# Sequence half of a two-stage image kernel: skip term moved to VectorE, second normalising to GpSimd, third B/C tap to ScalarE and GpSimd, new order on every engine

## The edit

- The two diagonal products per sequence leave `mix`. In `gate`, VectorE does D*xs + y into the PSUM bank with two operations of 128x256 per pair, and then multiplies with the gate as before. Each head's product in `mix` now starts its own accumulation.
- The second normalising (`norm` on VectorE, four operations) becomes `norm_h` on GpSimd, two operations over the whole tile.
- The B/C convolution has its second tap from ScalarE (`second_tap(x, 2)`) and added on GpSimd (`add_tap(x, 2)`), as the x parts have, in place of a VectorE operation.
- In `decays`, the two products of a chunk come first and then the two mask products.
- PSUM banks, waits and the orders on all engines are new. ScalarE's pass has three table loads (before five). A few constants are made on other engines.

```diff
-        UT, HT, F1 = 0, 2, 4
-        X_BANK, BC_BANK, Z_BANK = (5, 2), 6, (0, 5)
-        CB, XT_BANK, D_BANK, Y_BANK = 4, (3, 5), (0, 2, 0, 2), (1, 3)
-        SS, OUT, F2 = 1, 4, 4
+        UT, HT, F1 = 5, 5, 0
+        X_BANK, BC_BANK, Z_BANK = (2, 1), 3, (1, 2)
+        CB, XT_BANK, D_BANK, Y_BANK = 6, (4, 2), (0, 0, 4, 4), (3, 4)
+        SS, OUT, F2 = 6, 5, 3
...
+            def norm_h(x):
+                pool.tensor_tensor(hc[:, :, :], z2[:, :, :], mv2[:, :, 0:1].to_broadcast([P, 4, P]),
+                                   ALU.subtract).then_inc(hc_p, 1)
+                pool.wait_ge(r2_p, x.n + 1)
+                pool.wait_ge(hc_p, x.n + 1)
+                pool.tensor_tensor(hn[:, :, :], hc[:, :, :], r2[:, :].unsqueeze(2).to_broadcast([P, 4, P]),
+                                   ALU.mult).then_inc(hn_p, 1)
...
                 pe.wait_ge(rz_d, x.n + 1)
                 pe.wait_ge(l4_p, x.n + 1)
                 if g == 0:
+                    held(pe.wait_ge, conv_d[1], x.n * 2 + 4, 2 * QUADS)
+                if g == 1:
+                    pe.wait_ge(e_a[0], x.n + 1)
+                if g == 2:
+                    held(pe.wait_ge, z2_d, x.n, QUADS)
+                    pe.wait_ge(dtx_d[0], x.n + 1)
+                if g == 3:
                     pe.wait_ge(e_a[2], x.n + 1)
-                if g == 1:
-                    pe.wait_ge(e_a[3], x.n + 1)
-                if g == 2:
-                    held(pe.wait_ge, rsv_d, x.n, QUADS)
-                if g == 3:
-                    held(pe.wait_ge, conv_d[1], x.n * 2 + 4, 2 * QUADS)
                 for half in range(2):
-                    dst = four(ps[:, D_BANK[g] + half, :])
-                    pe.matmul(dst, l4[:, g, :], rz[:, 4 * half:4 * half + 4, :], start=True, stop=False)
-                    mm = pe.matmul(dst, ident_b[:, :], mask_b[:, :].unsqueeze(1).to_broadcast([P, 4, P]),
-                                   start=False, stop=True)
+                    pe.matmul(four(ps[:, D_BANK[g] + half, :]), l4[:, g, :], rz[:, 4 * half:4 * half + 4, :],
+                              start=True, stop=False)
+                for half in range(2):
+                    mm = pe.matmul(four(ps[:, D_BANK[g] + half, :]), ident_b[:, :],
+                                   mask_b[:, :].unsqueeze(1).to_broadcast([P, 4, P]), start=False, stop=True)
                 mm.then_inc(d_mm[g], 1)
 
             def mix(x, g):
                 pe.wait_ge(m_d[g], x.n + 1)
                 pe.wait_ge(dtx_d[g // 2], x.n + 1)
                 if g == 2:
-                    pe.wait_ge(e_a[1], x.n + 1)
+                    pe.wait_ge(e_a[3], x.n + 1)
                 bank, at = Y_BANK[g // 2], (g % 2) * DINNER
-                for j in range(2):
-                    pe.matmul(ps[:, bank, at + j * P:at + (j + 1) * P], diag[:, j, :], xs[:, x.s, j, g, :],
-                              start=(g % 2 == 0 and j == 0), stop=False)
                 for h in range(HEADS):
                     j, low = h // 4, HEADDIM * (h % 4)
                     mm = pe.matmul(ps[low:low + HEADDIM, bank, at + j * P:at + (j + 1) * P],
                                    dtx[:, g // 2, at + HEADDIM * h:at + HEADDIM * (h + 1)],
-                                   mmat[:, g, h * P:(h + 1) * P], start=False, stop=(g % 2 == 1 and h >= 4))
+                                   mmat[:, g, h * P:(h + 1) * P], start=True, stop=True)
                 mm.then_inc(y_mm[g], 1)
...
-                act.wait_ge(px_mm[j], x.n + 1)
-                act.activation(tap1[:, j], four(ps[:, X_BANK[j], :]), ACT.Identity, scale=conv_w[:, j, 2:3]).then_inc(tap1_a[j], 1)
+                act.wait_ge(px_mm[j] if j < 2 else pb_mm, x.n + 1)
+                act.activation(tap1[:, j], four(ps[:, X_BANK[j] if j < 2 else BC_BANK, :]), ACT.Identity, scale=conv_w[:, j, 2:3]).then_inc(tap1_a[j], 1)
...
-                first = 2 if j < 2 else 1
-                if k == first:
+                if k == 2:
                     dve.wait_ge(tap_a[j], x.n + 1)
-                    if j < 2:
-                        dve.wait_ge(tap1_a[j], x.n + 1)
+                    dve.wait_ge(tap1_a[j], x.n + 1)
...
                 for j in range(2):
+                    y = ps[:, Y_BANK[pair], :].rearrange("p (g j n) -> p g j n", g=2, j=2)[:, :, j, :]
+                    dve.wait_ge(xs_a[j], x.n + 1)
+                    ins = dve.scalar_tensor_tensor(out=y, in0=xs[:, x.s, j, 2 * pair:2 * pair + 2, :], scalar=dcol[:, j:j + 1],
+                                                   in1=y, op0=ALU.mult, op1=ALU.add)
+                ins.then_inc(skip_d[pair], 1)
+                for j in range(2):
                     dve.wait_ge(zs_a[j], x.n + 1)
+                dve.wait_ge(skip_d[pair], x.n + 1)
...
-            def norm(x):
-                dve.wait_ge(mv2_d, x.n + 1)
-                dve.wait_ge(r2_p, x.n + 1)
-                for g in range(4):
-                    ins = dve.tensor_scalar(hn[:, g, :], z2[:, g, :], mv2[:, g, 0:1], r2[:, g:g + 1],
-                                            ALU.subtract, ALU.mult)
-                ins.then_inc(hn_d, 1)
```

More of the change, by code:

```diff
@@ L646, in sequence_block @@
         zin, zres, outb = (sb(n, [P, 2, 4, P]) for n in ("zin", "zres", "outb"))
-        zresb, uc, u, z2, z2b, hn = (sb(n, [P, 4, P]) for n in ("zresb", "uc", "u", "z2", "z2b", "hn"))
+        zresb, uc, u, z2, z2b, hc, hn = (sb(n, [P, 4, P]) for n in ("zresb", "uc", "u", "z2", "z2b", "hc", "hn"))
         ut, ht, gl = (sb(n, [P, 4 * P]) for n in ("ut", "ht", "gl"))
         acc = sb("acc", [P, 3, 4, P])
-        tap1 = sb("tap1", [P, 2, 4, P])
+        tap1 = sb("tap1", [P, 3, 4, P])
         xs = sb("xs", [P, 2, 2, 4, P])
@@ L690, in sequence_block @@
         tap_a, tap1_a, xs_a, zs_a, e_a, sq_a = (
-            sems("tap_a", 3), sems("tap1_a", 2), sems("xs_a", 2), sems("zs_a", 2), sems("e_a", 4), sems("sq_a", 2))
+            sems("tap_a", 3), sems("tap1_a", 3), sems("xs_a", 2), sems("zs_a", 2), sems("e_a", 4), sems("sq_a", 2))
         st1_d, mv1_d, v_d, vu_d, vr_d, vx_d, dt_d, dta_d, hi4_d, q_d, rz_d = (
             sem(n) for n in ("st1_d", "mv1_d", "v_d", "vu_d", "vr_d", "vx_d", "dt_d", "dta_d", "hi4_d", "q_d", "rz_d"))
[L695 to L701, removed]
+        rsv_d, z2_d, st2_d, mv2_d, fin_d = (
+            sem(n) for n in ("rsv_d", "z2_d", "st2_d", "mv2_d", "fin_d"))
+        conv_d, dtx_d, m_d, gate_d, skip_d = (
+            sems("conv_d", 3), sems("dtx_d", 2), sems("m_d", 4), sems("gate_d", 2), sems("skip_d", 2))
+        r1a_p, r1_p, uc_p, u_p, l4_p, ry_p, zresb_p, r2a_p, r2_p, z2b_p, hc_p, hn_p = (
+            sem(n) for n in ("r1a_p", "r1_p", "uc_p", "u_p", "l4_p", "ry_p", "zresb_p", "r2a_p", "r2_p", "z2b_p", "hc_p", "hn_p"))
+        add_p, sqs_p = sems("add_p", 3), sems("sqs_p", 2)
         def col(src):
@@ L816, in body @@
                 if c:
+                    add_ffb(c)
                     root_y(c)
@@ L819, in body @@
                     root(p, r1, mv1, mv1_d, r1a_p, r1_p)
+                if c:
+                    add_fc2b(c)
+                    root(c, r2, mv2, mv2_d, r2a_p, r2_p)
+                    norm_h(c)
+                if p:
                     norm_u(p)
                 if a_:
+                    add_tap(a_, 2)
                     add_tap(a_, 0)
-                if c:
-                    root(c, r2, mv2, mv2_d, r2a_p, r2_p)
-                if a_:
                     add_tap(a_, 1)
-                if c:
-                    add_fc2b(c)
                 if b:
-                    add_ffb(b)
+                    add_squares(b, 0)
                     add_squares(b, 1)
-                    add_squares(b, 0)
             pipeline(pool, QUADS, body)
@@ L846, in _ @@
             pe.wait_ge(wc_ready, 2)
-            pe.wait_ge(const_p, 2)
-            pe.wait_ge(const_d, 4)
+            pe.wait_ge(const_p, 1)
+            pe.wait_ge(const_d, 3)
             pe.wait_ge(const_a, 2)
@@ L870, in project_z @@
                 if j == 0:
-                    held(pe.wait_ge, e_a[0], x.n, QUADS)
+                    held(pe.wait_ge, e_a[1], x.n, QUADS)
+                    pe.wait_ge(conv_d[1], x.n * 2 + 2)
                 if j == 1:
@@ L957, in turn_h @@
             def turn_h(x):
-                pe.wait_ge(hn_d, x.n + 1)
+                pe.wait_ge(hn_p, x.n + 1)
+                held(pe.wait_ge, e_a[3], x.n + 2, QUADS)
                 for g in range(4):
@@ L968, in ffn2 @@
                 pe.wait_ge(gl_a, x.n + 1)
+                held(pe.wait_ge, gate_d[0], x.n + 2, QUADS)
                 for g in range(4):
@@ L974, in body @@
                 p, a_, b, c = at(0), at(1), at(2), at(3)
+                if b:
+                    turn_x(b, 0)
                 if a_:
@@ L977, in body @@
                 if b:
+                    turn_x(b, 1)
+                if a_:
+                    project_dt(a_)
+                if b:
+                    decays(b, 0)
+                    decays(b, 2)
                     cross(b)
```

(132 more changed lines are left out.)

43 lines of the change are left out of this document (12 added, 31 removed).

## The computation

```python
u = layernorm(z, ln1)
z_gate, xBC, dt = split(u @ in_proj_w.T)              # 256, 384, 8
xc = silu(causal_conv(xBC, conv_w, 4 taps) + conv_b)  # xs 256, B 64, C 64
dt = softplus(dt + dt_bias);  A = -exp(A_log)
h = h * exp(dt * A) + (dt * xs) * B                   # per head, step by step
y = (h . C) + D_param * xs                            # D_param * xs is the skip term
yg = y * silu(z_gate)
yn = yg * rsqrt(mean(yg ** 2) + 1e-5) * ssm_norm_w
z = z + (yn @ out_proj_w.T) @ ff.T + ff_b
h = layernorm(z, ln2)                                 # the second normalising
out = z + gelu(h @ fc1.T + fc1_b) @ fc2.T + fc2_b
```

## The kernel as it stood

| what | before |
|---|---|
| time, median of 3 | 4763.44 us |
| profiled execution, its own time / its span | 4766.68 us / 4764.9 us |
| TensorE busy (matmul) | 4554.8 us, 96% |
| VectorE busy | 3660.8 us, 77% |
| ScalarE busy | 3139.4 us, 66% |
| GpSimd busy | 1843.1 us, 39% |
| GpSimd add of a tap, 128x508 (L773) | 256 times, 1274 ns |
| GpSimd add of the bias, 128x512 (L809) | 46 times in 3000 to 4000 us, 1277 ns |

### Its profile

How to read it: one execution, slowest core, us unless ns; L and a number is a source line. 1 busy time by engine, 2 the same in 40 slices (tenths; PEclk the granted TensorE clock), 3 DMA queues, 4 the chain that set the end, 5 groups by cost and what they waited for, 6 DMA issues and landing times.

```text
span 4764.9 us, 97955 instructions
## 1 busy us (share of the span) xinstructions
PE 4554.8 (96%) x33735; PEld 3332.8 (70%) x33735; DVE 3660.8 (77%) x9341; ACT 3139.4 (66%) x4388; POOL 1843.1 (39%) x2082
## 2 busy tenths in 40 slices
PE   7999899989998999599999999999999999999998
PEld 4788578857885787366666666666666666666665
DVE  4556555655565466599999999999999999999997
ACT  4211421152115211599999999999999999999997
POOL 0011001100110011356565656565565656565654
PEclk9999999999999999799999999999999999999999
DMA  2022201220122022111111111111111111111110
GB/s 81 7 67 71 71 15 62 70 69 15 62 71 67 6 66 68 39 36 37 35 37 35 36 36 35 37 35 37 35 37 35 37 35 37 35 37 36 35 37 23
DMA packets 216375, 205.64 MB, mean 43 GB/s; under 512 B 15904, under 2 KB 150688, under 8 KB 216224
## 3 DMA queue, kind: packets, MB, share of 16 engines
q1 hardware_dynamic: 216224, 203.58, 13.5%
HBM read 136.41 MB, written 67.11 MB: 43 GB/s over the span
## 4 chain that ended last, share of the span: by engine, by line
PE 31%; ACT 24%; issue 3%; DVE 0%; ACTq 0%; POOL 0%; POOLq 0%; DVEq 0%
PE g_ps L935 6%; PE g_ps L931 5%; PE g_ps L874 5%; ACT g_acc L1041 4%; ACT L1101 3%; ACT L1135 3%; PE g_ps L919 3%; ACT g_tap L1046 3%; PE g_ps L903 3%; ACT g_emat L1078 3%; PE g_ps L920 3%; PE g_ps L965 2%; ACT g_gl L1093 2%; ACT L1098 2%; ACT g_bmat L1054 2%
## 5 line engine op out<-in xcount | busy, mean ns | idle before, releaser
L1186 DVE SCALAR_TENSOR_TENSOR g_acc<-g_ps,g_conv_w,g_acc 128x504 f32<-128x504 f32 (+2 forms) x896 | 652.9, 729 | 11.2 <-ACT g_tap L1046 11.1
L1243 DVE TENSOR_TENSOR g_mmat<-g_emat,g_ps 128x1024 f32<-128x1024 f32 x512 | 617.4, 1206 | 0.6 <-PE g_ps L892 0.6
L388 ACT ACTIVATE f_conv_v<-f_ps,f_bias 128x512 f32<-128x512 f32 x128 | 88.1, 689 | 782.4 <-PE f_ps L219 782.4
L1078 ACT ACTIVATE g_emat<-g_ps 128x1024 f32<-128x1024 f32 x512 | 494.8, 1018 | 42.3 <-PE g_ps L920 42.3
L919 PE MATMUL g_ps<-g_rz,g_l 128*128 128x512 f32 x1024 | 479.9, 530 | 28.2 <-ACT g_emat L1078 26.2
L217 PE MATMUL f_ps<-f_s_hi,f_wf_hi 128*128 128x512 f32 x1152 | 468.5, 407 | 2.4 <-DVE f_s_lo L405 2.4
L219 PE MATMUL f_ps<-f_s_hi,f_wf_lo 128*128 128x512 f32 x1152 | 458.0, 398 | 0.0
L218 PE MATMUL f_ps<-f_s_lo,f_wf_hi 128*128 128x512 f32 x1152 | 457.0, 397 | 0.0
L768 POOL TENSOR_TENSOR g_sqs<-g_sq 128x256 f32<-128x256 f32 x256 | 186.9, 730 | 657.7 <-ACT g_sq L1083 657.7
L920 PE MATMUL g_ps<-g_mask_b,g_ident_b 128*128 128x512 bf16 x1024 | 399.4, 390 | 0.0
L540 POOL TENSOR_SCALAR f_rstd<-f_mv 128x4 f32<-128x4 f32 x128 | 37.1, 290 | 839.7 <-DVE f_mv L421 839.7
(11 more groups left out here) (181 smaller groups left out, 12457.6 us busy)
## 6 DMA issues: line engine op xcount, KB each, us to landing
f_xt<-in_x_cols SPq DMA_DIRECT2D x128, 256.0 KB, 2.9
f_xres<-in_x SPq DMA_DIRECT2D x128, 256.0 KB, 2.6
z<-f_zout SPq DMA_DIRECT2D x128, 256.0 KB, 2.0
g_zin<-z SPq DMA_DIRECT2D x128, 256.0 KB, 2.7
g_zres<-z SPq DMA_DIRECT2D x128, 256.0 KB, 2.7
out<-g_outb SPq DMA_DIRECT2D x128, 256.0 KB, 2.0
f_wf_raw<-in_w_f SPq DMA_DIRECT2D x1, 576.0 KB, 5.1
g_wx<-in_in_proj_t SPq DMA_DIRECT2D x1, 192.0 KB, 2.5
```

Source lines behind the costliest of these rows:

```text
L1078: act.activation(emat[:, g, :].rearrange("p (b n) -> p b n", b=2), ps[:, D_BANK[g]:D_BANK[g] + 2, :], ACT.Exp).then_inc(e_a[g], 1)
L1186: dve.scalar_tensor_tensor(out=acc[:, j, :, k:], in0=four(ps[:, bank, :])[:, :, 0:P - k], scalar=conv_w[:, j, 3 - k:4 - k], in1=acc[:, j, ...
L1243: dve.tensor_tensor(mmat[:, g, :].rearrange("p (h n) -> p h n", h=HEADS), emat[:, g, :].rearrange("p (h n) -> p h n", h=HEADS), ps[:, CB, ...
```

## On the chip

Change in run time: -5.8%.

The changed kernel took 4487.64 us (median of 4 runs, 4485.54 to 4490.54) against 4764.15 us for the kernel before (4 runs): a ratio of 0.9416, 95% interval 0.9402 to 0.943. That is 276.5 us less, or 2.16 us for each of the 128 chunks. The forecast was 4562 us with a range of 4495 to 4650 us: the way was right, and the gain lay beyond the near end of the range.

A forecast was written before the change was run, and what follows sets the result against it. TensorE was taken as the limit: 21.5 us less 2.0 leaves 19.5 us a pass, expected as about 20.2 with waits and near-equal engines; 1.55 us x 128, about 200 us off, gave 4562 us, range 4495 to 4650.

The forecast's parts named there:

- TensorE sets the pace: In the sequence half's passes before the change, TensorE was taken as the limit, working 21.5 us of a 21.74 us pass.
- TensorE's sum: TensorE's work per pass: loses four diagonal skip bursts of 0.44 to 0.64 us, about 2.0 us, leaving about 19.5 us.
- I find few waits ... ScalarE's tail ... comes back about 0.4 to 0.8 us late: New order followed: ScalarE's next-chunk tap, table load and first exponential return 0.4 to 0.8 us late each pass.
- The other wait that was named: In the new order, the first feed-forward product on TensorE waits for ScalarE's affine; no separate size was given.
- With three engines within 1 us of each other: TensorE about 19.5, VectorE 18.7 and ScalarE 18.4 us a pass were expected to give a pass of about 20.2 us.
- VectorE's sum: VectorE per pass: loses 2.4 us of normalising and a 0.73 us tap, gains 1.6 us of skip operations: about 18.7 us.
- The normalising: Second normalising leaving VectorE: four operations of 0.68 us, nearly end to end, counted as 2.4 us net of overlap.
- The way to a slower end: Loop through GpSimd's root and normalising, or VectorE's skip waiting on products, above 21.8 us; at 22.3, 4835 us; slower: chance 0.07.

## Review

### Why the prediction missed: the direction and the sums held, and a late ScalarE was counted as a late pass

The forecast was 4562 us (range from 4495), the measured time 4487.6. The main cause of the measured outcome is that TensorE alone sets the pass of the changed kernel and has 1.78 us fewer products in it. The diagonal skip products put back alone, with all else as changed, brought the kernel from 4487.6 to 4712.4 us: 225 of the 276.5 us. That they could be cashed in is owed to the rest of the change. Taking the same products out of the kernel before, with nothing in their place, gained only 36 to 38 us (4725.7 us), and putting the second normalising back on VectorE alone in the changed kernel cost 285 us (4772.7 us). Products off TensorE and normalising off VectorE are both needed; the parts do not add up. Whether the two table loads fewer, the moved B/C tap and the new orders are each needed was not tried.

- **"TensorE sets the pace" in the kernel before: only half of it.** TensorE was 99% busy, but about 0.3 us a pass behind it stood a second limit, a loop through ScalarE and VectorE. The chain of waits before showed it: some 10 us of each pass lay on ScalarE. In the kernel without the products, also cutting one table load of 1.28 us gained 0.26 us a pass, because VectorE's normalising grew by 1.02 us. After the change the chain is TensorE alone, so the loop no longer held it, and the forecast's subtraction from TensorE's work came out.
- **TensorE's sum: right.** The prediction took 21.5 us of products less 2.0 us, so 19.5 us a pass; the pass is 19.60 us, all of it TensorE. The four bursts were sized at 2.0 us, which is what they take in the old order (0.44, 0.64, 0.45 and 0.45), and measure 1.78 us in the new one. The rest of the change is worth 0.33 us a pass (21.71 us before, 21.38 us with the products put back): TensorE's idle 0.2 us a pass is gone, and the bursts are 0.2 us shorter; other steps moved both ways by 0.2 us or less. Alternating the decay products again gave 4494.0 us, so about 6 us of it are the grouping.
- **The failed step: "I find few waits ... ScalarE's tail ... comes back about 0.4 to 0.8 us late", which turned 19.5 us into a pass of 20.2 us.** The lateness is there: in the changed kernel the table load ends at 3005.06 us, 0.46 us after the products for the first exponential (3004.60). It costs nothing. The next decay product that needs this exponential starts at 3006.60, behind the B.C products (1.08 us) that stand between them in TensorE's order, and the exponential is over at 3006.10. The step counted a late engine as a late pass, without asking what TensorE has to do in between. The other wait that was named, of the first feed-forward product for ScalarE's affine, is at most 0.2 us a pass (the product is 1.05 us in the chain, 0.88 before). With one table load fewer on ScalarE (Silu for Gelu) the kernel took 4489.9 us, no less, so ScalarE's total work does not set the pass; that run left the lateness at 0.46 us, so that it costs nothing is read from the trace, where TensorE is busy for all of 1,000 us, and not from a run without it. The 0.6 us a pass too many is 0.6 x 128 = 77 us, and the forecast was 74 us too high. That is the miss.
- **"With three engines within 1 us of each other" a pass of 20.2 us was expected: the numbers right, the conclusion wrong.** VectorE at 19.0 (forecast 18.7), ScalarE at 18.5 (18.4) and GpSimd at 16.3 us (16.5) did not add a wait to the pass. An in-order engine that always finds its next input ready can be at 100% with its neighbours at 97 and 94%.
- **VectorE's sum: near, and 0.3 us low.** The skip operations were put at 1.6 us and measure 1.75 us a pass.
- **The normalising: taken as 2.4 us of VectorE's work, it is in part a wait for GpSimd.** In 1,000 us of the kernel before, its operations of 128x128 last from 0.33 to 1.32 us: half of them (92) have no GpSimd operation beside them and take 0.33 to 0.34 us, the other half take 0.72 to 1.32 us. They read and write SBUF only, without PSUM. In the kernel before without the skip products, one ScalarE table load fewer moved them earlier: their mean went from 669 to 924 ns, and VectorE filled up to 99%. The Trainium skill ("Advanced Engine Details and Errata", Mode Summary) says "The second Vector SBUF port is shared with GPSIMD", and that VectorE instructions that use both ports and GpSimd's block each other. The traces agree for VectorE, whose lengthened operations end within 0.1 us after a GpSimd operation's end, and not for GpSimd, whose additions keep 1.28 us. The weighing with a PSUM operand is 1.21 us in all kernels, though GpSimd is busy for 600 us of 1,000 before the change and 831 us after it.
- **The way to a slower end** was a loop through GpSimd's root and normalising above 21.8 us. It is not closed: TensorE never waits, and VectorE waits 11 us in 1,000, none of it for the products of the skip. With the normalising back on VectorE such a loop did close, at 4772.7 us, and its chain of waits is 37% of the span VectorE and 3% GpSimd.
- **What a profile could have told.** The Trainium skill ("Perfetto Trace Analysis", Identifying the Most-Contended Engine) warns that TensorE's busy share is a poor measure of how close a kernel is to its roofline, since products are pipelined. As a sign of what a cut on TensorE is worth, the share alone misled here: at 99% in the kernel before, taking the bursts away gained 36 to 38 us. The chain of waits told the two cases apart. Where it was TensorE alone, the time followed the products within 2% (225 us against 1.78 x 128 = 228); where a quarter of the span was ScalarE, it did not.

### What to carry to other kernels

When the engines of a software pipeline are within a few per cent of each other, sum each one's work for the new kernel. The highest sum is the least that a pass can take. In the changed kernel it was the pass (19.6 us); in the old order without the products it was 20.4 us and the pass 21.4, and with the normalising back on VectorE 21.4 us and the pass 21.9. So first look whether the chain of waits leaves the busiest engine. Where it doesn't, add a wait only where a late result is needed by the very next instruction of the engine that sets the pace, and count what stands in between first. A cut on the busiest engine is worth the distance to the next limit in the same kernel, so undo the parts one at a time from the new kernel and do one alone in the old one: 225 us against 38 us at most here. Before a SBUF-only operation is priced on VectorE, look at the spread of its durations: a minimum of 0.33 and a maximum of 1.32 us for one shape meant here that it waited for GpSimd, and the ends that fall on GpSimd's ends told so.

### What was not expected of the hardware

- One shape of VectorE operation (SBUF to SBUF, 128x128, fp32, two scalars) took from 0.33 to 1.32 us, by whether GpSimd was in an operation; its mean moved from 669 to 924 ns when only one table load of ScalarE was cut. Relieving one engine made another one's instructions longer.
- A table load took 1.28 us, and the first activation began 0.02 us after it (3005.06 and 3005.08 us). The Trainium skill ("ScalarE: Activation LUTs", What ACT_TABLE_LOAD costs) gives about 1283 ns for the load, which agrees, and a drain of about 1380 ns beside it, of which this trace shows nothing: the activation ahead of the load ended at 3003.77 us, and the load began at 3003.78.
- A burst of four products of the skip term took 0.44 to 0.45 us in the new order. In the old one three bursts of a pass took as much, and one took 0.64 us: the one that stands right behind the sixteen products of the mixing step ahead. In the new order no burst stands so. That this is the reason was not tried.
